# A transformer layer: last feed-forward product with unscaled weights, scale and residual on VectorE, centring after the sum

### What is the reference?

```python
# x: (16, 512, 128); after attention, its residual and a layer norm:
def ffn(x):
    h = silu((x @ w1.T) * s1) * ((x @ w2.T) * s2)      # 512 wide
    h = gelu((h @ h1.T) * sh1)
    h = gelu((h @ h2.T) * sh2)
    return (h @ w3.T) * s3                             # 128 wide
x = layernorm(x + ffn(x))      # over the 128 features; no gain, no bias
```

### Which lines change?

w3 is kept as it comes, without scales and centring, and split like the others; its low part counts in the test for the branch, so that layer D too has two products per chunk in the exact branch. VectorE then forms u = D x s3 + x1, ScalarE and VectorE split u into parts, and two matmuls with the centring matrix write the centred sum to the bank that layer D used. The order within a tile changes as well: the spread of tile t-2 stands ahead of the first chunk of layer B, layer D ahead of the third, the centring behind the fourth, and the variance behind the second chunk of layer A. In the last tile the diagonals come behind the fourth chunk of layer C.

```diff
@@ TensorE
             def layer_d(t, par):
                 wait(pe, f_y, t)
-                mm(bank_d[:], center[:], x_hi[:, par, :], start=True, stop=False)
-                mm(bank_d[:], center[:], x_lo[:, par, :], start=False, stop=False)
                 for kc in range(FC):
                     wait(pe, f_cl, FC * t + kc + 1)
-                    last = three(bank_d[:], w3_hi[:, kc, :], w3_lo[:, kc, :], c_hi[kc], c_lo[kc],
-                                 start=False, stop=(kc == FC - 1))
+                    last = layer(bank_d[:], w3_hi[:, kc, :], w3_lo[:, kc, :], c_hi[kc], c_lo[kc],
+                                 start=(kc == 0), stop=(kc == FC - 1))
                 last.then_inc(f_d, 1)
+
+            def centre(t):
+
+                wait(pe, f_ul, t + 1)
+                mm(bank_d[:], center[:], u_hi[:], start=True, stop=False)
+                mm(bank_d[:], center[:], u_lo[:], start=False, stop=True).then_inc(f_e, 1)
...
             def tile(t, par, before, left):
-                layer_b(t, 0)
                 if two_before(t):
                     f_spread(t - 2)
+                layer_b(t, 0)
                 layer_b(t, 1)
-                layer_b(t, 2)
                 if before:
                     layer_d(t - 1, 1 - par)
+                layer_b(t, 2)
                 layer_b(t, 3)
                 if before:
-                    f_variance(t - 1)
-                for what, c in mlp_order(left):
+                    centre(t - 1)
+                for n, (what, c) in enumerate(mlp_order(left)):
                     layer_a(t + 1, 1 - par, c) if what == "a" else layer_c(t, c)
+                    if before and n == VAR2_AT:      # VAR2_AT, DIAG_AT = 1, 5
+                        f_variance(t - 1)
...
                 layer_d(NB - 1, (NB - 1) % 2)
+                centre(NB - 1)
                 f_variance(NB - 1)
@@ ScalarE
+            def whole_hi(t):
+                wait(act, f_uv, t + 1)
+                wait(act, f_e, t)
+                A(u_hi[:], rc[:], ACT.Copy).then_inc(f_uh, 1)
...
             def tile(t, par, before, left):
-                b_chunk(t, 0)
                 if two_before(t):
                     rstd_evac(t - 2)
+                b_chunk(t, 0)
                 b_chunk(t, 1)
+                if before:
+                    whole_hi(t - 1)
                 b_chunk(t, 2)
+                b_chunk(t, 3)
                 if before:
                     square(t - 1)
-                b_chunk(t, 3)
@@ VectorE, preparation of w3
-                    for c in range(FC):
-                        prep(V.tensor_tensor(w3[:, c, :], w3[:, c, :], s3_row[:], ALU.mult))
-                    prep(V.tensor_reduce(w3_mean[:], w3, AX_X, ALU.add))
-                    prep(V.tensor_scalar(w3_mean[:], w3_mean[:], 1.0 / P, None, ALU.mult))
-                    for c in range(FC):
-                        prep(V.tensor_scalar(w3[:, c, :], w3[:, c, :], w3_mean[:, c:c + 1], None, ALU.subtract))
...
+                if b == 1 and k == 12:
+                    prep(V.tensor_reduce(low_parts[:, 2 + 2 * FC:3 + 2 * FC],
+                                         w3_lo[:].rearrange("p c n -> p (c n)").bitcast(F32), AX_X, ALU.max,
+                                         apply_absolute_value=True))
@@ VectorE, feed-forward
             def split_x1(t, par):
-                wait(dve, f_d, t - 1)
...
+            def whole(t):
+                wait(dve, f_d, t + 1)
+                V.scalar_tensor_tensor(rc[:], bank_a[:], s3[:, 0:1], x1[:, bass.ds(value(t * T), T)], ALU.mult,
+                                       ALU.add).then_inc(f_uv, 1)
+
+            def whole_lo(t):
+                wait(dve, f_uh, t + 1)
+                V.tensor_tensor(u_lo[:], rc[:], u_hi[:].bitcast(F32), ALU.subtract).then_inc(f_ul, 1)
...
             def tile(t, par, before, left):
-                b_chunk(t, 0)
                 if two_before(t):
                     second_norm(t - 2, par)
+                b_chunk(t, 0)
                 b_chunk(t, 1)
-                b_chunk(t, 2)
+                if before:
+                    whole(t - 1)
                 if left:
                     split_x1(t + 1, 1 - par)
+                if before:
+                    whole_lo(t - 1)
+                b_chunk(t, 2)
                 b_chunk(t, 3)
-                if before:
-                    guess(t - 1)
-                elif isinstance(t, int):
+                if not before:
                     first_norm(NB - 1)
-                for what, c in mlp_order(left):
+                for n, (what, c) in enumerate(mlp_order(left)):
                     a_chunk(t + 1, c) if what == "a" else c_chunk(t, c)
-                    if before and (what, c) == (("a", 3) if left else ("c", 1)):
+                    if before and n == VAR2_AT:
+                        guess(t - 1)
+                    if before and n == (DIAG_AT if left else FC - 1):
                         on_diagonals(t - 1)
```

More of the change, by code:

```diff
@@ L82, in build_layer @@
     PREP_WVO = PREP_MQ + 2 + G + 2
-    PREP_RAW = PREP_WVO + 4 + 2 * FC + 2 + 2
-    PREP_WIDE = PREP_RAW + 4 * FC + 2 + 2 * FC + 2
+    PREP_RAW = PREP_WVO + 4 + 2
+    PREP_WIDE = PREP_RAW + 4 * FC + 2 + 2 * FC + 1 + 2
     PREP_ALL = PREP_WIDE + 2 + 1
@@ L143, in build_layer @@
         w3_hi, w3_lo = sb("w3_hi", [P, FC, P], F32R), sb("w3_lo", [P, FC, P], F32R)
-        w3_mean = sb("w3_mean", [P, FC])
+        u_hi, u_lo = sb("u_hi", [P, T], F32R), sb("u_lo", [P, T], F32R)
         s1h = sb("s1h", [P, FC])
@@ L149, in build_layer @@
         sh2 = sb("sh2", [P, FC])
-        s3_row = sb("s3_row", [P, P])
+        s3 = sb("s3", [P, 1])
         center_f = sb("center_f", [P, P])
@@ L204, in build_layer @@
         diag_hi, diag_lo = sq_hi, sq_lo
-        low_parts = sb("low_parts", [P, 2 + 2 * FC])
+        low_parts = sb("low_parts", [P, 2 + 2 * FC + 1])
         has_low = sb("has_low", [P, 1])
@@ L251, in build_layer @@
         f_a, f_b, f_c, f_d = sem("f_a"), sem("f_b"), sem("f_c"), sem("f_d")
+        f_uv, f_uh, f_ul, f_e = sem("f_uv"), sem("f_uh"), sem("f_ul"), sem("f_e")
         f_t = sem("f_t")
@@ L324, in steps @@
             return seq
+        VAR2_AT, DIAG_AT = 1, 5
         def two_before(t):
@@ L347, in _ @@
                 sp.dma_start(dst[:], src).then_inc(s_load["small"], 16)
-            sp.dma_start(s3_row[:], w3_s.partition_broadcast(P)).then_inc(s_load["small"], 16)
+            sp.dma_start(s3[:], w3_s.rearrange("(p o) -> p o", o=1)).then_inc(s_load["small"], 16)
             def stack(n, par, g, again=True):
@@ L914, in c_chunk @@
                 gelu(t, c, f_c, sh2, c_hi, (f_d, t), s_used, used, f_cg)
+            def whole_hi(t):
+                wait(act, f_uv, t + 1)
+                wait(act, f_e, t)
+                A(u_hi[:], rc[:], ACT.Copy).then_inc(f_uh, 1)
             def square(t):
-                wait(act, f_d, t + 1)
+                wait(act, f_e, t + 1)
                 wait(act, f_var, t)
@@ L964, in _ @@
             rstd_evac(NB - 2)
+            whole_hi(NB - 1)
             square(NB - 1)
@@ L1085, in attention_output_weights @@
                 assert count[0] == PREP_WVO
-            w3 = raw_hi[:, 2 * F:3 * F].rearrange("p (c n) -> p c n", c=FC)
             def mlp_weights(b, k):
@@ L1097, in mlp_weights @@
                     split_weight(w2_hi[:], w2_lo[:], raw_hi[:, F:2 * F])
-                if b == 0 and k == 6:
-                    for c in range(FC):
-                        prep(V.tensor_tensor(w3[:, c, :], w3[:, c, :], s3_row[:], ALU.mult))
-                if b == 0 and k == 7:
-                    prep(V.tensor_reduce(w3_mean[:], w3, AX_X, ALU.add))
-                    prep(V.tensor_scalar(w3_mean[:], w3_mean[:], 1.0 / P, None, ALU.mult))
-                if b == 0 and k == 8:
-                    for c in range(FC):
-                        prep(V.tensor_scalar(w3[:, c, :], w3[:, c, :], w3_mean[:, c:c + 1], None, ALU.subtract))
                 if b == 0 and k == 10:
@@ L1260, in _ @@
             second_norm(NB - 2, NB % 2)
+            whole(NB - 1)
+            whole_lo(NB - 1)
             guess(NB - 1)
```

### What does the profiler show before the change?

One profiled execution on the slowest core, in us unless ns is written; L12 is line 12 of the kernel. 1 busy time (PEld: TensorE's weight loads), 2 busy tenths in 40 slices (PEclk: granted clock), 3 DMA queues, 4 the chain that ended last, 5 costly groups with the idle time before them and its releaser, 6 DMA issues.

```text
span 972.9 us, 18005 instructions
## 1 busy us (share of the span) xinstructions
PE 896.9 (92%) x5186; PEld 587.2 (60%) x5186; DVE 651.8 (67%) x1825; ACT 561.4 (58%) x1005; POOL 292.4 (30%) x572
## 2 busy tenths in 40 slices
PE   5889899999999999999999788999999999999994
PEld 4535455555554555555554356777777777777773
DVE  3787966776667676767687135767666667676763
ACT  2134655565646555655556547666666666666662
POOL 1012323232323332332333322333333333333331
PEclk9588999999999999999999979999999999999997
DMA  5314223222322233222311000000000000000000
GB/s 156 106 42 115 50 57 89 67 59 57 81 71 68 47 76 77 66 52 68 85 48 46 2 1 1 11 12 11 11 11 11 11 11 11 11 11 11 11 12 22
DMA packets 30163, 42.89 MB, mean 44 GB/s; under 512 B 9648, under 2 KB 10800, under 8 KB 29872
## 3 DMA queue, kind: packets, MB, share of 16 engines
q1 hardware_dynamic: 28928, 42.05, 16.5%
q10 hardware_dynamic: 1200, 0.41, 0.2%
HBM read 12.54 MB, written 4.19 MB: 17 GB/s over the span
## 4 chain that ended last, share of the span: by engine, by line
PE 47%; issue 25%; DVE 12%; POOL 11%; ACT 3%; DMA 1%; POOLq 1%; SPq 1%; DVEq 0%; ACTq 0%
PE bank_max L570 7%; POOL qs L478 6%; PE bank_pv L612 5%; PE bank_pv L692 5%; PE bank_s L602 5%; PE bank_pv L693 4%; PE bank_pv L623 4%; PE bank_b L671 3%; POOL newton_t L474 2%; PE bank_a L503 2%; PE bank_a L504 2%; PE bank_a L505 2%; DVE mx L1042 2%; PE bank_a L529 2%; DVE mx L1038 1%
## 5 line engine op out<-in xcount | busy, mean ns | idle before, releaser
L837 ACT ACTIVATE probs<-bank_s 128x512 f32<-128x512 f32 (+1 forms) x352 | 187.2, 559 | 144.2 <-PE bank_s L602 140.9
L570 PE MATMUL bank_max<-ks,qs 96*128 96x256 f32 (+2 forms) x512 | 177.2, 389 | 39.0 <-DVE mx L1042 17.7
L1042 DVE CUSTOM_DVE_ANT_0 bank_max<-bank_max,max_mask 128x384 f32<-128x384 f32 (+1 forms) x256 | 157.5, 637 | 81.2 <-issue 79.2
L692 PE MATMUL bank_pv<-qs,h_hi 128*128 128x512 f32 x512 | 206.9, 404 | 2.3 <-POOL qs L478 0.9
L693 PE MATMUL bank_pv<-qs,h_hi 128*128 128x512 f32 x512 | 203.1, 397 | 0.0
L570 PEld LDWEIGHTS bank_max<-ks,qs 96*128 96x128 f32 x512 | 95.2, 198 | 132.9 <-DVE mx L1042 53.8
L602 PE MATMUL bank_s<-qs,ks 98*128 98x512 f32 (+1 forms) x352 | 145.0, 414 | 2.0 <-ACT probs L837 2.0
L441 POOL TENSOR_TENSOR gate<-mean_of 128x1 f32<-128x1 f32 x128 | 25.2, 197 | 374.8 <-ACT probs L837 374.8
L904 ACT ACTIVATE tmp<-bank_pv,sh 128x512 f32<-128x512 f32 x128 | 88.2, 689 | 76.1 <-PE bank_pv L693 54.5
L692 PEld LDWEIGHTS bank_pv<-qs,h_hi 128*128 128x128 f32 x512 | 97.1, 190 | 34.6 <-POOL qs L478 11.1
L693 PEld LDWEIGHTS bank_pv<-qs,h_hi 128*128 128x128 f32 x512 | 97.2, 190 | 21.8
(11 more groups left out here) (190 smaller groups left out, 1475.2 us busy)
## 6 DMA issues: line engine op xcount, KB each, us to landing
qs<-q_hi SPq DMA_DIRECT2D x252, 64.0 KB, 2.0
x_f<-xT_dram SPq DMA_DIRECT2D x32, 256.0 KB, 2.7
qs<-q_lo SPq DMA_DIRECT2D x128, 64.0 KB, 2.0
out_dram<-tmp SPq DMA_DIRECT2D x16, 256.0 KB, 2.0
qs<-nmT SPq DMA_DIRECT2D x64, 8.0 KB, 1.9
tmp<-h1T_dram SPq DMA_DIRECT2D x1, 1024.0 KB, 5.0
tmp<-h2T_dram SPq DMA_DIRECT2D x1, 1024.0 KB, 5.6
tmp<-wqT_dram SPq DMA_DIRECT2D x1, 512.0 KB, 3.4
```

Of the source, the lines that this page charges most:

```text
L570: last = mm(bank_max[x % 2][:, m * 256:m * 256 + width], qs[0:K3, par, at:at + P], ks[0:K3, par, g, 0:width], start=(m == 0), stop=not both)
L692: mm(dst, w_hi, m_hi, start=start, stop=False)
L837: A(probs_of(j)[:, h:h + n, :], bank_s[k % 2][:, 0:n * width_of[j]].rearrange("p (h t) -> p h t", h=n), ACT.Exp).then_inc(s_exp, 1)
L1042: V.tensor_tensor_reduce(scores, scores, max_mask[:, T - width:T], 1.0, LOWEST, ALU.add, ALU.max, mx[:, at:at + 1]).then_inc(s_mx, 1)
```

### What were the times without the change?

| | |
|---|---|
| median of three runs | 974.73 us (974.59 to 975.46) |
| the profiled execution: its own time, its span | 974.6 us, 972.9 us |
| granted TensorE clock, mean share of full speed | 0.965 |
| TensorE busy, whole span | 896.9 us (92%) |
| VectorE / ScalarE / GpSimd busy | 651.8 (67%) / 561.4 (58%) / 292.4 us (30%) |
| 700 to 750 us: TensorE / VectorE / ScalarE / GpSimd busy | 49.81 / 34.47 / 33.05 / 16.24 us of 50 |
| 950 to 973 us: TensorE busy, granted clock | 10.24 us of 23, 0.69 |

### What was predicted before the run?

The prediction took TensorE to set the pace in the feed-forward part, with new stalls at each tile's start. From 975 us, +21 for the tiles, +6 at the end and -5 for early gains gave about 997 us, range 984 to 1008.

### What happened to the run time?

The edit cost 7.7% of the run time.

The changed kernel takes 1049.11 us (1047.51 to 1050.89) against 974.66 us for the kernel before in the same rounds: 1.0765 times as long, 95% interval 1.0743 to 1.0786. The profiled execution took 1048.37 us, its span is 1046.6 us (972.9 before), and its mean granted clock 0.931 (0.965).

What follows compares the result with a forecast made beforehand.

Steps and rivals of the forecast that it cites:

- The kernel gets slower because the spread comes too early: Tile start: rstd's spreading matmuls, moved ahead of the first hidden chunk, leave TensorE standing about 2.3 us for the diagonals.
- GpSimd makes it worse: Tile start: GpSimd's remainders, 1.43 us each, run all through VectorE's diagonals; expected stall 2.3 to 3.4 us.
- The sum on VectorE is covered by two chunks: Ahead of the centring pair: two hidden layer chunks (3.7 us) cover sum, copy and rest, roughly 2.7 us.
- Four matmuls fewer per tile, 0.94 us: Last layer: two products instead of three for each of four chunks saves 0.94 us per tile, some 14 us over 15.
- The end, +6 us: Kernel end: diagonals after the last remainder, about +4 us; 3.3 us more behind layer D, itself 1.5 us shorter.
- 2.8 us assumed, 3.4 at most: Tile start: TensorE's stall for the diagonals, expected at 2.3 to 3.4 us and entered in the tile as 2.8 us.
- 3 us from less weight preparation on VectorE: Early in the kernel: less weight preparation on VectorE gives back some 3 us.
- 1 to 2 us from the first tiles: First tiles, which have no spread: they give back 1 to 2 us.
- about 0.4 of old waits: Within each tile: stalls of the kernel before, now hidden, take 0.4 us off the tile.
- The predicted tile: Feed-forward part: 23.84 - 0.94 - 0.4 + 2.8 = 25.3 us per tile, +1.5 us in 14 tiles, +21 us.

### Why was the prediction right in its direction and wrong in its size?

The forecast was about 997 us (984 to 1008), 22 us more than before; measured were 1049.1 us, 74 us more. The main cause is the new order within a tile. The spread of the reciprocal root (two matmuls) now opens the tile and waits for the diagonals on which VectorE puts that root; VectorE finishes them about 4 us later. TensorE, full before, stands for 4.06 us per tile, and then its clock is at half (1.2 instead of 2.4 GHz) for 3.4 us, or behind five of the fourteen waits for some 6 us. That move alone, made in the kernel before, costs 44 us (1020.7 us); undone in the changed kernel, it gives 39 us back (1009.8 us). A second part of the order, variance and Newton's steps placed later, puts GpSimd's work beside VectorE's diagonals: with two of the three Newton steps left out the changed kernel takes 1008.4 us, and with the spread put back as well 986.3 us.

What the prediction had right:

- **The kernel gets slower because the spread comes too early.** The prediction read from the trace that the diagonals end some 2.3 us behind the tile's start and that the first chunk of layer B used to hide most of that. With the spread moved ahead in the kernel before, the wait was 2.27 us; in the changed kernel with two Newton steps left out it was 2.53 us.
- **GpSimd makes it worse.** Variance and Newton's steps come later, so the low parts of the activations that GpSimd computes (its remainders) fall on the diagonals. The tile with the clock held takes 26.57 us with three steps and 24.97 us with one: 1.6 us per tile.
- **The sum on VectorE is covered by two chunks.** In every tile but the last TensorE starts the centring without a wait.
- **Four matmuls fewer per tile, 0.94 us.** The count fell by 64. It stands in the tile's sum below, but the waits outweigh it six times over.
- **The end, +6 us.** From layer C's last matmul to the end it is 27.1 us in place of 21.1: +6.0 us. The parts agree too: layer D starts 4.1 us later, for which the prediction had about 4, and from its start to the square of the centred sum it is 6.8 us in place of 5.1, for which it had 3.3 - 1.5.

Where it failed:

- **A fall of the clock stood nowhere in the sum.** The prediction priced the waiting time alone and let the matmuls behind it run at their usual pace. Behind the wait these start 0.43 us apart instead of 0.235 for as long as the clock is at half. With the wait filled by 14 useless matmuls the clock stays at 1.00, and the tile falls from 28.41 to 26.57 us, the kernel to 1021.0 us. This term is 1.84 us per tile on average, 26 us over 14 tiles, and the largest of the misses.
- **The wait was mis-sized: 2.8 us assumed, 3.4 at most, 4.06 measured.** The prediction counted on one slow pass of the diagonals, the 1.91 us seen in the kernel before. It did not name the two tiny VectorE instructions ahead of them, on 128x4 elements. Beside GpSimd's four remainders in a row they took 1.28 and 1.18 us, against 0.16 us each with two Newton steps left out. The difference to 2.8 us is 1.26 us per tile, 18 us.
- **3 us from less weight preparation on VectorE.** Layer A's first product starts at 563.2 us, before the change at 562.2 us, and in the other kernels between 560.8 and 565.1 us, with the old preparation as with the new. No gain can be seen.
- **1 to 2 us from the first tiles** can't be seen either. Up to the first spread the kernel is 3.9 us later; its wait of 4.06 us would explain that, but this spread also stands one chunk of 1.9 us sooner in the tile.

The 26 and 18 us and the 4 to 5 us of gains that did not come are 48 to 49 of the 52 us between 997 and 1049; the rest is not traced.

Per tile: 23.82 us before, less 0.94 for four matmuls and about 0.4 of old waits that the new one swallows, plus 4.06 for the wait and 1.84 for the clock, is 28.4 us, the measured 28.41. (The 0.4 us is the prediction's own figure and was not measured apart.) The predicted tile was 25.3 us.

The new algebra has little to do with the loss. With the spread put back, two of the three Newton steps left out, layer D behind the third chunk and the centring two chunks behind it, all of the algebra is in place and the kernel takes 977.8 us against 975.6 us for the kernel before on the same chip, a tile 23.65 us against 23.82. Of its gain of 0.94 us per tile 0.17 us is left; the rest turned into waits for VectorE's and GpSimd's chain even there. That a kernel with all three Newton steps and such an order comes out ahead is not shown.

The two rules of the Trainium skill that bear on this:

- TensorE: Matmul & The Clock Gate, section Part 1, What's actually happening, gives the array two clocks, 1.2 and 2.4 GHz, chosen "based on how busy the PE has been recently". The trace agrees: 0.43 us between matmuls behind the wait against 0.235 us, a granted clock of 0.52 there (713.7 to 717.2 us), and 1.00 throughout once the wait is filled.
- SBUF — State Buffer, section SBUF: two separate sides, says that VectorE and GpSimd share a port pair which the one that starts first holds for its whole instruction, where VectorE's instruction reads two inputs from SBUF against a GpSimd instruction that reads SBUF too, or runs in a mode that uses both port pairs. The trace agrees for the 128x4 subtraction, which has two such inputs: 0.16 us alone, it took 1.18 us, close to the 1.25 us (4.99 / 4) of one remainder. The 128x4 cast, with one input, took 1.28 us; in which mode it ran the trace does not show.

### What carries over to other kernels?

Before a wait is moved ahead of work, look up in the trace when the thing waited for is done, and charge the hidden work that the wait loses as well as every engine that will now be busy beside its producer; a tiny instruction in that chain can cost a whole instruction of GpSimd. A wait of TensorE has two prices, the idle time and the half clock that can follow it, here 4.06 and 1.84 us per tile. Fewer matmuls pay only if the chain on the other engines, which then sets the tile, is shortened too.

### What was not expected of the hardware?

- A wait of 2.27 us behind a full stretch brought the clock down in eleven tiles of the kernel before with the spread moved ahead, and left it up in two (27.2 and 25.63 us per tile). A slightly longer one of 2.53 us, in the changed kernel with two Newton steps left out, brought it down in seven tiles and left it up in six. In the changed kernel 4.06 us brought it down every time. With the spread put back, idle times of 0.3 to 0.7 us, four in a tile, brought it down once, at 626.4 us, and not again up to 950 us, though they were the same in every tile.
- Fourteen useless matmuls in each wait made the kernel 28 us faster.
- Two VectorE instructions on 4 columns took 1.28 and 1.18 us beside GpSimd, seven to eight times their 0.16 us; in the kernel before, where GpSimd mostly stood idle there, their medians were 0.19 and 0.16 us.
